# Identity products on the matrix engine during three normalisations and at the entry of the first attention

## What was changed

After each step of VectorE in the second, third and fourth normalisation (16 statistics, 12 steps of the chain) the matrix engine multiplies the identity by itself once or twice; between the transposes it does so after every second one. The first normalisation does none of this. Before the second block of the first attention waits for its data, it does 24 such products. They all go to PSUM bank 7, which nothing reads at that time.

```diff
-def layernorm_transposed(nc, tag, X, xh, xl, ident, PS, meanwhile=None, nrm=None, ahead=None):
+def layernorm_transposed(nc, tag, X, xh, xl, ident, PS, meanwhile=None, nrm=None, ahead=None, warm=True):
...
             if "tensor" in ahead:
                 ahead["tensor"](pe)
+
+            def occupy():
+
+                nc.tensor.matmul(PS[:, 7, 0:P], ident[:, :], ident[:, :], start=True, stop=True)
+
+            if warm:
+                for n in range(1, NT + 13):
+                    pe.wait_ge(dve_done, n)
+                    for _ in range(1 if n <= NT else 2):
+                        occupy()
             for g in range(4):
                 for a in range(4):
                     pe.wait_ge(norm_ready, 4 * g + a + 1)
                     ins = nc.tensor.transpose(PS[:, g, a * P:(a + 1) * P], nrm[:, g * 4 + a, :], ident[:, :])
-                ins.then_inc(tr_ready, 1)
+                    if a == 3:
+                        ins.then_inc(tr_ready, 1)
+                    if warm and a % 2 == 0:
+                        occupy()
...
-                "scalar_then": lambda act: clear_values(act, 0), "tensor": lambda pe: pe.wait_ge(filled, 2)})
+                "scalar_then": lambda act: clear_values(act, 0), "tensor": lambda pe: pe.wait_ge(filled, 2)}, False)
...
+                for _ in range(24):
+                    nc.tensor.matmul(PS[:, 7, 0:P], ident[:, :], ident[:, :], start=True, stop=True)
                 pe.wait_ge(filled, 11)
                 pe.wait_ge(one_ld, 192)
                 for x in by_step[-1]:
```

## The program it belongs to

```python
x = x + attn_a(layernorm(x))   # 16 heads of 8, rotary, causal softmax
x = x + ffn(layernorm(x))      # 2 shared + 8 routed experts (top 2), 128 -> 256 -> 128, silu
x = x + attn_b(layernorm(x))   # 16 heads of 64, rotary, full softmax
x = x + ffn(layernorm(x))      # the same experts again

def layernorm(x, eps=1e-5):
    m, v = mean(x), var(x)
    return (x - m) / sqrt(v + eps)
```

## Where the time went without the edit

| what | us |
|---|---|
| time, median of 3 runs | 1593.67 (1593.23 to 1597.41) |
| time of the profiled execution | 1597.33 |
| span of the profiled execution | 1595.6 |
| matrix engine busy | 1481.0 (93%) |
| VectorE busy | 1322.5 (83%) |
| ScalarE busy | 1026.6 (64%) |
| mean granted clock of the matrix engine | 0.963 |
| second normalisation: first statistics, last transpose group, first product of the next block | 335.99, 351.06, 353.97 |
| third: the same | 539.69, 551.27, 554.17 |
| fourth: the same | 1384.92, 1399.40, 1402.31 |
| first attention: first DMA issue of its second block, first score product | 48.47, 51.44 |

### Its profile

One profiled execution on the slowest core, in us unless ns is written; L12 is line 12 of the kernel. 1 busy time (PEld: TensorE's weight loads), 2 busy tenths in 40 slices (PEclk: granted clock), 3 DMA queues, 4 the chain that ended last, 5 costly groups with the idle time before them and its releaser, 6 DMA issues. The chain is left out here.

```text
span 1595.6 us, 26374 instructions
## 1 busy us (share of the span) xinstructions
PE 1481.0 (93%) x8202; PEld 1182.8 (74%) x8202; DVE 1322.5 (83%) x2168; ACT 1026.6 (64%) x1764; POOL 549.4 (34%) x506
## 2 busy tenths in 40 slices
PE   5699999959999669999999999999999999689897
PEld 4366666537878558888888888888888888577786
DVE  7877777557888739999999999999999999768796
ACT  5266556725545348888778787788877787345453
POOL 4111212120444235443354433554334540112452
PEclk9899999979999779999999999999999999879999
DMA  4500010020540295444453344444444431203400
GB/s 137 171 21 21 20 38 3 1 100 11 112 91 1 89 284 117 87 94 105 93 116 81 79 105 105 105 90 86 100 98 99 109 88 40 79 21 90 111 14 27
DMA packets 88769, 129.22 MB, mean 81 GB/s; under 512 B 9088, under 2 KB 63488, under 8 KB 88704
## 3 DMA queue, kind: packets, MB, share of 16 engines
q1 hardware_dynamic: 88224, 126.82, 32.9%
q0 software_dynamic: 480, 1.57, 0.5%
HBM read 46.40 MB, written 15.86 MB: 39 GB/s over the span
## 5 line engine op out<-in xcount | busy, mean ns | idle before, releaser
L253 ACT ACTIVATE ab_PTh<-PS 128x512 fp32r<-128x512 f32 x512 | 279.0, 598 | 149.5 <-PE PS L207 147.9
L259 DVE TENSOR_TENSOR ab_PTl<-PS,ab_PTh 128x512 fp32r<-128x512 f32 x512 | 329.4, 685 | 42.8 <-ACT ab_PTh L253 38.3
L233 DVE TENSOR_REDUCE ab_nmax<-PS 128x1 f32<-128x1024 f32 x256 | 311.2, 1216 | 8.6 <-PE PS L195 8.6
L239 ACT ACTIVATE ab_probs<-PS,ab_nmax 128x1024 f32<-128x1024 f32 x256 | 288.3, 1126 | 0.0
L207 PE MATMUL PS<-ident,ab_probs 128*128 128x128 f32 x2048 | 266.3, 273 | 0.4 <-DVE ab_PTl L259 0.3
L207 PEld LDWEIGHTS PS<-ident,ab_probs 128*128 128x128 f32 x2048 | 237.7, 141 | 27.6 <-issue 1.4
L193 PE MATMUL PS<-ab_K,ab_QS 128*128 128x512 f32 x512 | 223.6, 437 | 8.7 <-PEq L1237 6.4
L712 DVE TENSOR_REDUCE pa_NMP<-PS 128x4 f32<-128x512 f32 x288 | 179.4, 684 | 56.9 <-PE PS L592 56.0
L195 PE MATMUL PS<-ab_K,ab_QS 128*128 128x512 f32 x512 | 202.2, 395 | 0.0
L224 PE MATMUL PS<-ab_PTl,ab_V 128*128 128x512 f32 x512 | 201.4, 393 | 0.0
L224 PE MATMUL PS<-ab_PTh,ab_V 128*128 128x512 f32 x512 | 200.3, 391 | 0.8 <-ACT ab_OT L269 0.8
(11 more groups left out here) (206 smaller groups left out, 2626.8 us busy)
## 6 DMA issues: line engine op xcount, KB each, us to landing
e_cw<-cw SPq DMA_DIRECT2D x16, 1024.0 KB, 25.2
ab_K<-ab_rh SPq DMA_DIRECT2D x62, 256.0 KB, 4.3
ab_K<-ab_T SPq DMA_DIRECT2D x62, 256.0 KB, 5.1
ab_T<-ab_raw SPq DMA_DIRECT2D x120, 128.0 KB, 2.3
ab_VS<-v_b SPq DMA_DIRECT2D x16, 512.0 KB, 5.4
ab_QS<-ab_rh SPq DMA_DIRECT2D x31, 256.0 KB, 2.9
ab_QS<-ab_T SPq DMA_DIRECT2D x31, 256.0 KB, 3.7
e_W<-in_f_w SPq DMA_DIRECT2D x20, 384.0 KB, 6.6
```

Source lines behind the costliest of these rows:

```text
L233: nc.vector.tensor_reduce(nmax[:, k % 4:k % 4 + 1], src, AX.X, ALU.max, negate=True).then_inc(A.max_ready, 1)
L239: nc.scalar.activation(prob[k % 2][:, 0:w], flat(bank(k))[:, 0:w], ACT.Exp, bias=nmax[:, k % 4:k % 4 + 1], scale=1.0, **kw).then_inc(A.p_r ...
L253: nc.scalar.activation(part(k, PTh, a, b), src(m, a, b), ACT.Copy).then_inc(A.ph_ready, 1)
L259: nc.vector.tensor_tensor(part(k, PTl, a, b), src(m, a, b), part(k, PTh, a, b), ALU.subtract).then_inc(A.pl_ready, 1)
```

## Expected

During normalisations the matrix engine waits for VectorE, then resumes at the lower clock. From 1593.7 us, less 2.5 for clock regained, plus 1.0 at the first attention's entry, gives 1592.2 us, range 1587.0 to 1597.0.

## Timing with the edit

About level: a run takes 0.43% more time than it did.

With the change the kernel takes 1600.09 us (median of 6 runs, 1596.88 to 1601.76), before it 1593.45 us (6 runs, 1590.47 to 1597.41). The ratio is 1.0043 with a 95% interval of 1.003 to 1.0056: slower by 6.6 us, 4.8 to 8.9. The profiled execution after took 1599.39 us, with a span of 1597.6 us and a mean granted clock of 0.981, against 0.963 before. The clock got better and the time worse.

A forecast was written before the change was run, and what follows sets the result against it.

The forecast's parts named there:

- The cost of a dummy: Wherever dummies run: one dummy product takes about 0.12 us of the matrix engine at full clock and 0.21 us at half.
- At the entry 24 dummies end at 53.4 us: First attention's entry: 24 dummies take 5.0 us at half clock; real work starts up to 2 us later, 1 us counted.
- The normalisations cost nothing: Second to fourth normalisation: dummies fill waits for VectorE, no cost in the sum; at worst each last transpose waits 0.2 us.
- A third to a half of the 6.9 us: Behind the three normalisations: full clock would save 6.0 us, 6.9 with last transposes; 2 to 3 us of it expected.
- The way to the slower side: Clock falls in every normalisation, last transposes wait 0.2 us, entry's 2 us reach the end: 1596.3 us; over 0.3% slower, 0.08.

## Afterwards

### Why the prediction was wrong

The forecast was 1592.2 us, a small gain, in a range of 1587.0 to 1597.0; measured were 1600.09, a loss of 6.6. **The main cause is the time that the dummy products take.** A float32 product of the identity with itself is two instructions of the matrix engine. At full clock 40 products, 80 instructions, took 9.20 us, 0.23 us a product, and the 24 products at the first attention's entry took 7.05 us, partly at half clock. They kept the engine busy after its real work was ready. With every dummy made a single instruction (a transpose), all else as in the change, the kernel took 0.9992 to 1.0009 of the time before, against 1.0043 for the change.

- *The cost of a dummy: 0.12 us at full clock, 0.21 at half.* This is the step that failed. A line of the trace with 16 matmuls in 2.04 us was read as 16 products; they are 8, two groups of four token tiles, each product as two instructions. The line with 8 matmuls in 1.91 us is four products in the same way. The count of matmuls and the code together would have told it. The 24 transposes at half clock took 5.35 us, 0.22 each, so a float32 product there is about 0.45 (an estimate, twice that). The Trainium skill, "FP8 and Floating Point Precision", section "TensorE Precision Notes", says that true float32 takes four passes through the array. The traces agree that it is costly: at full clock a product of 512 columns of the rounded parts, one instruction, follows the next in 0.23 us, and a float32 product of 128 columns takes as long.
- *At the entry 24 dummies end at 53.4 us, 2 us after the real work of before had started, and of these 1 us counts.* They ended at 55.6, the real work started 4.2 us late, and the first exponential 3.2 us late. At half clock throughout they would have ended between 59 and 60 (an estimate, 24 times 0.45 us from 48.8); the clock rose under them, and the granted clock was 1.00 from 52 us on. So a faster matrix engine did give something there, which the prediction had put at nothing: 1.0 us between the first score product and the first exponential. None of the remaining 3.2 us was taken up: the last product for a score maximum of that attention still came 3.2 us later (304.9 against 301.7 us). With the normalisations' dummies alone the kernel took 1.0019 of before, so the entry's dummies are worth 3.8 us of the change, give or take 3. Halving the delay to 1 us had nothing behind it. The 5.0 us counted for the 24 dummies hold where each is a single instruction: with those the real work started at 53.52.
- *The normalisations cost nothing, and at worst 0.2 us for each last transpose.* The dummies behind VectorE's steps were taken as filling idle time. In the third normalisation VectorE's steps last 0.17 to 0.25 us, and behind each hang one or two dummies of 0.23 us or more, so a queue builds up. 80 instructions from 539.8 to 550.5 us stood ahead of a tile that VectorE began to scale at 545.35: +3.7 us. Of these some 1.6 us are there because the first dummies ran at half clock (0.50 at 540 to 542 us); where all ran at full clock the stage took 2.1 us more than before. In the experts' normalisations, where steps of VectorE last up to 1.7 us, the stages changed by -0.4 and +0.6 us, which is not clear of their scatter: in the traces without dummies there they took 17.3 to 18.0 and 17.0 to 17.9 us. With dummies in the third normalisation alone the kernel took 1.0012 of before with 80 instructions, and 0.9999 with 56.
- *A third to a half of the 6.9 us that the half clock was counted to cost, 2 to 3 us, comes back.* The size was nearly right, 2.1 us between the two traces, but not where it came from. Behind the third normalisation the products found the full clock, and the second attention took 828.9 us. It took 827.9 to 829.1 in all five traces with dummies there and 830.3 to 832.1 in the three without. In two of the five the clock had fallen by the first product, but it came back after some 3 us instead of 4 to 5; that their second attention is as short as that of the others suggests that later falls have a part in these 2 us. Behind the second the clock fell just as the products began and nothing came. Behind the fourth the products ran at full clock, and the store of the routing weights came at 1440.63 us against 1440.50, although the stage had begun 2.2 us later. Of these 2 us only 0.2 are left at the end of the trace: from that store to the first add of the output behind the long wait, where the program waits for the weights read back from DRAM, took 57.2 us, against 55.6 before. In the chains of before and after (an "issue" piece is time for which the profile names no releaser):

```profile
1440.50 1.53 DMA cw<-e_cT
1442.04 15.48 DMA e_cw<-cw
...
1487.23 8.85 issue
1496.12 1.28 POOL e_Y L845
```

```profile
1440.63 1.53 DMA cw<-e_cT
1442.18 16.11 DMA e_cw<-cw
...
1487.99 9.79 issue
1497.82 1.27 POOL e_Y L860
```

That longer stretch is not shown to be the change's. In the eight traces it took 55.6 to 58.2 us, and the 55.6 of before is the shortest of all. With the dummies as single instructions it took 56.1, and there the whole stage was 2.5 us shorter than before. Nor do dummies alone set the time up to the store: it came 35.7 to 36.1 us after the stage's first product in the three traces with them and 38.1 to 38.3 in four without, but 35.7 in a fifth without them, the one with dummies in the third alone.
- *The way to the slower side: the clock falls all the same, each last transpose waits 0.2 us and the entry's 2 us count in full, 1596.3 us.* It named the right two places, the entry and transposes behind dummies, and had the one at 2 us instead of 3.2 and the other at 0.2 instead of up to 3.7.

The sum by the two traces: entry +3.2, second normalisation -0.4, third +3.7, fourth +0.6, second attention -1.9, second experts -0.2, together +5.0 us of the measured 4.8 to 8.9. It leaves out the rest of the first attention (-1.45) and the first experts (-1.56), which vary by as much where the code is the same.

Open: the entry's 24 products alone cost 7.3 us (4.8 to 9.9), with 3.9 us to be seen in the trace, and 48 cost 12.3 (9.6 to 15.1) with 8.6 to be seen. The step between them, 5.0 us for 4.7, agrees with a delay passed on one to one; where the surplus of some 3 us lies the traces do not settle. In both the second experts took longer than before, 194.7 and 194.9 against 193.3 us, and the wait for the routing weights was 57.1 and 57.4 us against 55.6; but that wait was as long with the whole change (57.2) and longer with the normalisations' dummies alone (58.2). The trace with 24 also had the half clock through 574 to 602 us, longer than any other.

### What to carry to other kernels

Work that only keeps an engine busy has to end before the real work is ready, at the lower clock too: add up its instructions, not its calls, and set the sum against the wait. Tie such work to steps of another engine only where those steps last longer than the work hung on each; otherwise a queue builds up ahead of the first real instruction. Here dummies in the normalisation ahead of the second attention made that attention about 2 us shorter; whether a gain ahead of a wait for a transfer reaches the end, one trace before and one after could not tell, since that wait alone varied by 2.6 us between traces.

### What the runs showed of the hardware

- A float32 product of 128 columns is two matmul instructions: 48 dummies a normalisation and 24 at the entry gave 336. A float32 transpose is one, and the same dummies as transposes gave 168.
- The clock can fall just before or as the real work begins, in spite of work before it. Behind the third normalisation it was full at the first products in three of five traces with dummies (with the change, with each dummy a single instruction, and with 56 instructions in the third alone), and 0.55 at 554 to 556 us with the normalisations' dummies alone, where the same 80 instructions had run at full clock. The idle stretch at the change of block, 1.66 us, was there in all of them.
- Falls of the clock come and go between executions of unchanged code: near the end of the first attention products ran at half clock in four traces (before, with single instructions, with 48 products at the entry, and with 56 instructions in the third normalisation), and the stretch from its first exponential took 272.3 to 272.6 us, against 270.9 to 271.0 in the four others. The Trainium skill, "TensorE: Matmul & The Clock Gate", Part 1, says that the number of products that start cold varies from run to run of the same kernel. These traces agree: with the code around it unchanged, 11, 9 and 10 of the second attention's first products ran at half clock in the three traces without dummies in the third normalisation.
